# Splitting the longest edge list of the graph attention over an empty slot, and moving the gelu ahead in each half

## What was changed

Slot 0 of each partition keeps as many edges as slot 1 has, and the rest of its list goes to slot 49, which was empty. Slot 49 starts with the same top score as slot 0 and sums of zero; both states are put together at the head of the gate stage, which takes one more exponential. The sources of slot 49 are gathered like those of the others, so there are 50 such gathers where there were 49. Buffers grow from 49 to 50 columns (not shown). In the loop, ScalarE does the gelu of a half ahead of the exponential and the staging of that half.

```diff
     def order_vector(dve, link, t):
...
-        link(dve.tensor_scalar(t["left"][:, :], b[:, 0:W], -1.0 / 64, float(SORTED), ALU.mult, ALU.add))
+        left = t["left"]
+        link(dve.tensor_scalar(left[:, 0:W], b[:, 0:W], -1.0 / 64, float(SORTED), ALU.mult, ALU.add))
+        link(dve.tensor_tensor(left[:, W:SLOTS], left[:, 0:1], left[:, 1:2], ALU.subtract))
+        link(dve.tensor_copy(left[:, 0:1], left[:, 1:2]))
         dve.sem_inc(t["cap_ready"], 1)
...
+        link(dve.tensor_tensor(b[:, W:SLOTS], b[:, 0:1], left[:, 0:1], ALU.add))
+        link(dve.tensor_copy(ki[:, 0:SLOTS], b[:, 0:SLOTS]))
...
     def indices_vector(dve, link, t):
...
-        dve.wait_ge(t["src_got"], 16 * W)
+        dve.wait_ge(t["src_got"], 16 * SLOTS)
...
     def most_gpsimd(pool, t):
-        pool.partition_all_reduce(most[:, 0:W], t["left"][:, :], P, REDUCE_MAX).then_inc(t["most_ready"], 1)
+        pool.partition_all_reduce(most[:, :], t["left"][:, :], P, REDUCE_MAX).then_inc(t["most_ready"], 1)
...
-                sources_gpsimd(pool, ta, range(W - LATE, W))
+                sources_gpsimd(pool, ta, range(W - LATE, SLOTS))
...
+                 dve.tensor_copy(own[:, W:SLOTS, GATV + HEADS:GATW], own[:, 0:1, GATV + HEADS:GATW]))
...
+                 dve.tensor_copy(top_score[:, W:SLOTS, :], top_score[:, 0:1, :]))
...
                     for half in range(2 * TURNS):
-                        exp_half(act, s * TURNS + half // 2, half % 2)
                         for u in units_of(half):
                             gelu(act, s * PER_LOOP + (FIRST_UNITS + u), u % EXPERTS, 2 * P)
+                        exp_half(act, s * TURNS + half // 2, half % 2)
...
             def _(act):
                 act.wait_ge(a_in, 1)
+                act.activation(ends[:, :, :], ends[:, :, :], ACT.Exp).then_inc(a_out, 1)
+                act.wait_ge(a_in, 2)
                 act.activation(rt[:, :], vr[:, :], ACT.Sqrt).then_inc(a_out, 1)
...
+                link(dve.tensor_tensor(tops[:, :, :], top_score[:, 0:1, :], top_score[:, W:SLOTS, :], ALU.max))
+                link(dve.tensor_tensor(ends[:, :, :], top_score[:, ::W, :], tops[:, :, :].to_broadcast([P, 2, HEADS]), ALU.subtract))
+                dve.sem_inc(a_in, 1)
+                dve.wait_ge(a_out, 1)
+                link(dve.tensor_tensor(shares[:, :, :].rearrange("p c (h e) -> p c h e", h=HEADS),
+                                       state[:, ::W, :].rearrange("p c (h e) -> p c h e", h=HEADS),
+                                       ends[:, :, :].unsqueeze(3).to_broadcast([P, 2, HEADS, EXPERTS + 1]), ALU.mult))
+                link(dve.tensor_tensor(state[:, 0:1, :], shares[:, 0:1, :], shares[:, 1:2, :], ALU.add))
                 link(dve.tensor_scalar(den[:, :, :], sv[:, :, :, EXPERTS], 1e-16, None, ALU.add))
```

More of the change, by code:

```diff
@@ L169, in edge_list @@
         t["lists_d"] = nc.dram_tensor("lists_d" + tag, [2, UNITS_MAX], I32).ap()
-        for n in ("left", "run", "copy", "times"):
-            t[n] = sb(n + tag, [P, W])
+        for n in ("left", "run", "copy"):
+            t[n] = sb(n + tag, [P, SLOTS])
+        t["times"] = sb("times" + tag, [P, W])
         t["upto"] = sb("upto" + tag, [P, SLOTS])
@@ L376, in order_vector @@
     def order_vector(dve, link, t):
-        link(dve.memset(ks[0][:, :], BIG_DEGREE), dve.memset(most[:, W:SLOTS], 0.0))
+        link(dve.memset(ks[0][:, :], BIG_DEGREE))
         link(dve.tensor_scalar(ks[1][:, 0:W], deg[:, :], -64.0, 64.0 * SORTED, ALU.mult, ALU.add))
@@ L406, in order_vector @@
              dve.tensor_reduce(b[:, 0:W], hot, AX.X, ALU.add))
[L408 to L412, removed]
+        link(dve.tensor_tensor(b[:, W:SLOTS], b[:, 0:1], left[:, 0:1], ALU.add))
+        link(dve.tensor_copy(ki[:, 0:SLOTS], b[:, 0:SLOTS]))
+        link(dve.tensor_scalar(row_i[:, :], ki[:, 0:SLOTS], ROUNDS - 1, None, ALU.bitwise_and),
+             dve.tensor_scalar(ki[:, 0:SLOTS], ki[:, 0:SLOTS], 5, None, ALU.logical_shift_right))
+        link(dve.tensor_copy(row_f[:, :], row_i[:, :]), dve.tensor_copy(t["run"][:, :], ki[:, 0:SLOTS]))
+        link(dve.tensor_scalar(t["copy"][:, :], row_f[:, :], float(SORTED // ROUNDS + 1), 1.0, ALU.mult, ALU.add),
              dve.tensor_scalar(b[:, 0:W], t["kw"][:, 0:W], node_id[:, 0:1], None, ALU.add))
@@ L472, in indices_vector @@
     def indices_vector(dve, link, t):
-        by_slot = t["idx"][:, 0:ROUNDS, 0:W].rearrange("p r s -> p s r")
-        link(dve.tensor_tensor(by_slot, iota[:, 0:ROUNDS].unsqueeze(1).to_broadcast([P, W, ROUNDS]),
-                               t["left"][:, :].unsqueeze(2).to_broadcast([P, W, ROUNDS]), ALU.is_lt))
-        dve.wait_ge(t["src_got"], 16 * W)
+        by_slot = t["idx"][:, 0:ROUNDS, :].rearrange("p r s -> p s r")
+        link(dve.tensor_tensor(by_slot, iota[:, 0:ROUNDS].unsqueeze(1).to_broadcast([P, SLOTS, ROUNDS]),
+                               t["left"][:, :].unsqueeze(2).to_broadcast([P, SLOTS, ROUNDS]), ALU.is_lt))
+        dve.wait_ge(t["src_got"], 16 * SLOTS)
         link(dve.scalar_tensor_tensor(raw[:, :, :], raw[:, :, :], zero_row, by_slot, ALU.subtract, ALU.mult))
         link(dve.tensor_scalar(by_slot, raw[:, :, :], zero_row, None, ALU.add),
-             dve.tensor_scalar(t["idx"][:, 0:ROUNDS, W:SLOTS], iota[:, 0:ROUNDS].unsqueeze(2), 0.0, zero_row, ALU.mult, ALU.add),
              dve.tensor_scalar(t["idx"][:, ROUNDS, :], iota[:, 0:SLOTS], 0.0, zero_row, ALU.mult, ALU.add))
@@ L535, in _ @@
                         pool.wait_ge(t["src_known"], 1)
-                        sources_gpsimd(pool, t, range(W))
+                        sources_gpsimd(pool, t, range(SLOTS))
                     @block.sync
@@ L630, in build @@
         zero, ones, last = sb("zero", [ROUNDS, ROUNDS]), sb("ones", [P, P]), sb("last", [1, P])
-        raw = sb("raw", [P, W, ROUNDS])
+        raw = sb("raw", [P, SLOTS, ROUNDS])
         row_f, row_i = sb("row_f", [P, SLOTS]), sb("row_i", [P, SLOTS], I32)
@@ L635, in build @@
         ki = sb("ki", [P, 64], I32)
-        most, nch, prow_f = sb("most", [P, SLOTS]), sb("nch", [P, SETS]), sb("prow_f", [P, W])
+        most, nch, prow_f = sb("most", [P, SLOTS]), sb("nch", [P, SETS]), sb("prow_f", [P, SLOTS])
         sc = [sb(f"sc{i}", [P, SETS]) for i in range(2)]
-        prow_i, nch_i = sb("prow_i", [P, W], I32), sb("nch_i", [P, 1], I32)
+        prow_i, nch_i = sb("prow_i", [P, SLOTS], I32), sb("nch_i", [P, 1], I32)
         slot_f, off_f, past_f = (sb(n, [P, UNITS_MAX // P]) for n in ("slot_f", "off_f", "past_f"))
@@ L1509, in own_vector @@
                  dve.tensor_tensor(many, own[:, 0:W, GATV + HEADS:GATW],
-                                   z_row[:, GATV:GATV + HEADS].unsqueeze(1).to_broadcast([P, W, HEADS]), ALU.add))
+                                   z_row[:, GATV:GATV + HEADS].unsqueeze(1).to_broadcast([P, W, HEADS]), ALU.add),
+                 dve.tensor_copy(own[:, W:SLOTS, GATV + HEADS:GATW], own[:, 0:1, GATV + HEADS:GATW]))
             link(dve.scalar_tensor_tensor(flat(both4[:, :, :]), flat(both4[:, :, :]), 0.2, flat(both4[:, :, :]), ALU.mult, ALU.max),
@@ L1514, in own_vector @@
             link(dve.tensor_tensor(many, many, low.unsqueeze(2).to_broadcast([P, W, HEADS]), ALU.mult))
-            link(dve.tensor_tensor(many, many, weight, ALU.add), dve.memset(top_score[:, W:SLOTS, :], 0.0),
-                 dve.memset(state[:, W:SLOTS, :], 0.0))
+            link(dve.tensor_tensor(many, many, weight, ALU.add), dve.memset(state[:, W:SLOTS, :], 0.0))
             link(dve.tensor_tensor(top_score[:, 0:W, :], many, weight, ALU.max))
             link(dve.tensor_tensor(weight, weight, top_score[:, 0:W, :], ALU.subtract),
-                 dve.tensor_tensor(many, many, top_score[:, 0:W, :], ALU.subtract))
+                 dve.tensor_tensor(many, many, top_score[:, 0:W, :], ALU.subtract),
+                 dve.tensor_copy(top_score[:, W:SLOTS, :], top_score[:, 0:1, :]))
             dve.sem_inc(own_known, 1)
@@ L1747, in build @@
         gy = sb("gy", [P, 2, EXPERTS, D])
+        tops, ends, shares = sb("tops", [P, 1, HEADS]), sb("ends", [P, 2, HEADS]), sb("shares", [P, 2, GATV])
         xp = [pb(f"xp{i}", [P, D]) for i in range(2)]
@@ L1804, in _ @@
                 act.wait_ge(a_in, 1)
+                act.activation(ends[:, :, :], ends[:, :, :], ACT.Exp).then_inc(a_out, 1)
+                act.wait_ge(a_in, 2)
                 act.activation(rt[:, :], vr[:, :], ACT.Sqrt).then_inc(a_out, 1)
-                act.wait_ge(a_in, 2)
+                act.wait_ge(a_in, 3)
                 act.activation(code[:, 0, :], found[:, 0, :], ACT.Exp).then_inc(a_out, 1)
@@ L1857, in _ @@
                 dve.sem_inc(a_in, 1)
-                dve.wait_ge(a_out, 1)
+                dve.wait_ge(a_out, 2)
                 link(dve.reciprocal(rt[:, :], rt[:, :]))
@@ L1883, in _ @@
                     if k == 0:
-                        dve.wait_ge(a_out, 2)
+                        dve.wait_ge(a_out, 3)
```

## The program it belongs to

```python
def _forward(x, edge_index, ...):            # M = 6250 nodes
    h = (x_flat @ W_gat).reshape(M, HEADS, NUM_EXPERTS)
    src = jnp.concatenate([edge_index[0], loops])
    dst = jnp.concatenate([edge_index[1], loops])
    a_src = (h * att_src).sum(-1)
    a_dst = (h * att_dst).sum(-1)
    e = leaky_relu(a_src[src] + a_dst[dst], 0.2)
    e_max = segment_max(e, dst)
    ee = exp(e - e_max[dst])
    denom = segment_sum(ee, dst)
    alpha = ee / (denom[dst] + 1e-16)
    agg = segment_sum(h[src] * alpha[:, :, None], dst) + b_gat
    scores = layernorm(agg, ln_gamma, ln_beta).reshape(M, HEADS, NUM_EXPERTS).mean(1)
    topk_s, topk_i = top_k(scores, 2)
    w = softmax(topk_s)
    for ei in range(4):
        g = where(topk_i == ei, w, 0.0).sum(-1)
        hh = gelu(x @ W1[ei] + b1[ei])
        out = out + g[..., None] * (hh @ W2[ei] + b2[ei])
```

## Baseline

| | before |
|---|---|
| median of 3 runs | 2734.39 us |
| profiled execution, its own time | 2741.97 us |
| its span | 2740.2 us |
| GpSimd busy | 1780.4 us (65%) |
| TensorE matmul busy | 1680.7 us (61%) |
| VectorE busy | 1346.4 us (49%) |
| ScalarE busy | 1010.0 us (37%) |
| last gather of the attention loop issued at | 2637.61 us |
| first gate step on VectorE at | 2648.17 us |

### Profiler output for the unedited kernel

One profiled execution on the slowest core, in us unless ns is written; L12 is line 12 of the kernel. 1 busy time (PEld: TensorE's weight loads), 2 busy tenths in 40 slices (PEclk: granted clock), 3 DMA queues, 4 the chain that ended last, 5 costly groups with the idle time before them and its releaser, 6 DMA issues. The chain is left out here.

```text
span 2740.2 us, 25364 instructions
## 1 busy us (share of the span) xinstructions
PE 1680.7 (61%) x6320; PEld 1268.4 (46%) x6320; DVE 1346.4 (49%) x3338; ACT 1010.0 (37%) x2407; POOL 1780.4 (65%) x1810
## 2 busy tenths in 40 slices
PE   0520038787676650267767767888788877788007
PEld 0420025555443440145645456766667666677006
DVE  8998836665999597313210032333333333332347
ACT  6620025454333330134544322444434443444106
POOL 1000647777777777777777777777777777777730
PEclk9965559999556585589986679999999999999558
DMA  6001353343334585433333311111111111111408
GB/s 207 0 8 60 129 178 114 114 115 117 109 112 117 161 271 154 107 102 98 101 103 106 104 32 43 35 34 42 42 42 42 27 42 42 42 42 42 164 22 309
DMA packets 105325, 255.51 MB, mean 93 GB/s; under 512 B 34542, under 2 KB 53784, under 8 KB 102042
## 3 DMA queue, kind: packets, MB, share of 16 engines
q0 software_dynamic: 72464, 135.26, 19.5%
q1 hardware_dynamic: 30224, 111.35, 11.2%
q10 hardware_dynamic: 2554, 7.97, 1.0%
HBM read 189.52 MB, written 68.19 MB: 94 GB/s over the span
## 5 line engine op out<-in xcount | busy, mean ns | idle before, releaser
L1449 POOL DMA_INDIRECT a_rows<-tab_gat,a_stage x760 | 729.7, 960 | 237.8 <-issue 231.1
L1238 POOL DMA_INDIRECT row_buf<-tab_gnn,tile_lists x557 | 557.5, 1001 | 186.5 <-issue 167.0
L1421 PE MATMUL sum_ps<-row_buf,Dr 128*128 128x256 f32 x1114 | 420.2, 512 | 308.3 <-DMA row_buf<-tab_gnn,tile_lists 307.4
L1640 PE MATMUL yp<-room 128*128 128x256 f32 x1568 | 415.5, 428 | 178.5 <-ACT room L1663 178.5
L1421 PEld LDWEIGHTS sum_ps<-row_buf,Dr 128*128 128x128 f32 x1114 | 251.5, 249 | 447.8 <-DMA row_buf<-tab_gnn,tile_lists 275.5
L1640 PEld LDWEIGHTS yp<-room 128*128 128x128 f32 x1568 | 336.6, 218 | 252.3 <-ACT room L1663 185.5
L1269 ACT ACTIVATE Dr<-cst,tile_lists 128x128 f32<-128x128 f32 x833 | 254.4, 387 | 538.3 <-PE sum_ps L1421 519.2
L1630 PE MATMUL hid<-XT,room 128*128 (+2 forms) x1600 | 352.7, 376 | 11.5 <-PEq L1079 11.5
L1238 POOL DMA_INDIRECT room<-tab_gnn,tile_lists x276 | 277.9, 1007 | 87.3 <-issue 72.9
L1630 PEld LDWEIGHTS hid<-XT,room 128*128 128x128 f32 x1600 | 300.6, 191 | 51.9 <-issue 11.6
L1475 DVE TENSOR_TENSOR a_e<-a_rows,kept 128x20 f32<-128x20 f32 x152 | 29.6, 195 | 526.8 <-DMA a_rows<-tab_gat,a_stage 519.6
(11 more groups left out here) (330 smaller groups left out, 2107.0 us busy)
## 6 DMA issues: line engine op xcount, KB each, us to landing
y_rest<-y_sb SPq DMA_DIRECT2D x24, 1024.0 KB, 3.9
src_rowsa<-room SPq DMA_DIRECT2D x32, 512.0 KB
XT<-y_rest SPq DMA_DIRECT2D x24, 512.0 KB, 10.1
a_rows<-tab_gat,a_stage POOLq DMA_INDIRECT x760, 2.4
room<-y_rest SPq DMA_DIRECT2D x19, 512.0 KB, 14.9
row_buf<-tab_gnn,tile_lists POOLq DMA_INDIRECT x557, 2.8
tab_gnn<-X SPq DMA_DIRECT2D x7, 896.0 KB, 7.3
x_again<-in_x SPq DMA_DIRECT2D x1, 6250.0 KB, 38.9
```

Source lines behind the costliest of these rows:

```text
L1238: pool.indirect_dma_start(rows[t % ROWS], None, tab_gnn, row_index(idx_i, t)).then_inc(landed[t % ROWS // 2], 16)
L1421: pe.matmul(ps[w % 3], Dr[:, t % (2 * BATCH_D), :], rows[t % ROWS], start=(j == 0), stop=(j == TPW - 1)).then_inc(summed, 1)
L1449: pool.indirect_dma_start(rows[:, q, r, :], None, tab_gat, row_index(stage[:, q, :], r)).then_inc(landed[q], 16)
L1640: mm = pe.matmul(yp[e_][:, v, :], hh[:, e_, k, v * P:(v + 1) * P], w2_sb[:, e_, k, :], start=(k == 0), stop=(k == FT - 1))
```

## A guess before measuring

The prediction took GpSimd, issuing the attention loop's gathers, to bound the kernel where the change acts. It summed 2734.4 - 25 (one iteration) + 1.3 + 0.6 (additions) = 2711 us, between 2685 and 2716 us.

## Timing with the edit

Change in run time: -0.94%.

The kernel after takes 2709.07 us (median of 4 runs, 2708.1 to 2710.46), the kernel before 2734.59 us beside it: a ratio of 0.9906, 95% interval 0.9889 to 0.9923, or 25.5 us less.

A forecast was written before the change was run, and what follows sets the result against it.

The forecast's parts named there:

- one iteration of the attention loop: Attention loop, paced by GpSimd's gathers: one iteration fewer most likely, 20 x 1.25 = 25 us, all on the path.
- The estimate of the lists: Slot lists: about 27 for the longest, 23 or 24 for the longest second one; three or four units fewer.
- GpSimd doesn't wait for it now, so it gains nothing: ScalarE's order in the attention loop: gelu first gains nothing, and the next indices still come in time.
- the additions: Source gather and gate stage: one more gather and the merge of states, added as 1.3 + 0.6 us.
- The merge in the gate stage: Before the gate's first step: four VectorE steps of about 0.2 us and a 0.4 us ScalarE round trip, together about 1.3 us.
- The gather of the 50th slot's sources: One more gather of sources on GpSimd: at most 1.3 us, part of it hidden in the hand-over.
- The strongest way to the other side: Attention loop: iterations stay 38, at about 1 in 6, and the additions alone make it 2737 us.
- The other fear: Attention loop: a staging held up behind a gelu adds a few us more.

## Review

### Why the prediction was right, and where it was not

The prediction, 2711 us for a measured 2709.07, rested on four steps: two held and two missed. One miss left out 5.1 us of gain, the other 2.2 us of cost; they partly cancel, so that the forecast came within 2 us is in part luck.

- **The main cause: one iteration of the attention loop went.** The prediction said that GpSimd's issue of gathers sets the pace of that loop to its end, and that the longest lists would shrink enough for one iteration, 20 gathers of 1.25 us, so 25 us. The profile shows 740 gathers for 760. With the whole change in place and the count of iterations alone forced back to 38 the kernel took 2733.53 us, against 2709.07 us with 37: the iteration is 24.5 us of the gain. The estimate of the lists was right too: 27 for the longest and 24 for the longest second one, 147 units for 150, which in groups of four is 37 iterations for 38.
- **Wrong step: "GpSimd doesn't wait for it now, so it gains nothing", of the gelu's new place.** The trace of before said otherwise: the loop's gathers have 6.7 us of idle time put down to another engine, and the prediction passed over them as 6.7 us of 967 us. But GpSimd sets the pace there, and those 6.7 us were nearly all one wait of 6.4 us, where the last gelus, waiting for TensorE, stood ahead of the exponential that lets VectorE free the gathers' buffers. With the new order alone, lists not split, the kernel took 2729.47 us beside 2734.57, 5.1 us less, and the wait was gone; with the split alone it took 2714.27 us, 5.2 us more than with both, and a wait of 5.0 us was there.
- **Mis-sized: the additions, 1.9 us in the sum, measured 4.1 us.** That is the difference between two kernels with the new order and 38 iterations, 2733.53 us with the split and 2729.47 us without. The merge in the gate stage was foreseen at 1.3 us and took 1.15. The gather of the 50th slot's sources was counted at half its 1.25 us, as partly hidden; it lay on the path in full, 1.3 us. Not foreseen at all: with 50 slots instead of 49 one step of VectorE at the hand-over from the layer before to the attention runs in 1.74 us instead of 3.15, and holds a gather beside it. The hand-over grew by 1.25 us; with that step written as 49 slots and 1, it was 1.0 us shorter again. Some 0.4 us aren't placed.
- **The strongest way to the other side**, an unchanged count of 38 iterations and 2737 us, didn't come about. Its price was too high as well: with 38 iterations the changed kernel took 2733.53 us beside 2734.57 us for the kernel before, a difference within the noise, since the new order pays for the split. The other fear, a staging of indices held up behind a gelu, didn't come about either: in the trace of after GpSimd waits in the loop for no more than 0.3 us at a time.

So -24.5 for the iteration, -5.1 for the order and +4.1 for the split make -25.5 us, where the prediction had -25 + 0 + 1.9 = -23.1. The three measured parts must add up, as each ends at the kernel where the next begins. The sign from outside that chain is the order's worth with the split in place, 5.2 us, known only roughly as those runs spread over 7.4 us.

### What to carry to other kernels

On the engine that sets the pace, every wait for another engine counts, however small its share: look up where it stands, and whether the change touches the engine it waits for. Where one engine works through two streams in a fixed order, the last units of one can hold up the other at the hand-over, though nothing is seen of it in the steady loop; here, moving one stream a share ahead took the wait away. A sum of additions needs the neighbours' view too: a step that gets faster can slow the engine beside it.

### What the runs showed of the hardware that had not been expected

A VectorE step over one source took 3.15 us for 49 slots of 32 elements and 1.74 us for 50 slots. An indirect gather of GpSimd, 0.94 us by itself, took 4.2 us when it met the step before and this fast one, and ended 0.17 us after the latter; beside the slow form a gather took 0.94 us. Beside steps with two sources gathers took longer as well: the second of the nodes' own rows 2.57 to 2.64 us in all six traces, the third 3.04 to 3.12 us in the three traces where the slow form followed.
